# A different order for the prologue of a convolution and mixture-of-experts kernel

## The chip, the cores and the metric

The kernel runs on one core of a Trainium2 chip, in float32 with matmuls in fp32r for the large products. The metric is the device time of one execution in microseconds (us).

## The reference

The input `x` holds 64 samples of 32 channels by 512 positions. Per sample, a grouped convolution along the positions (4 groups of 8 channels, 9 taps, padding 4) is followed by a per-sample, per-channel context term and a bias. Its output goes as 2048 tokens of 512 through a dense layer and through 8 experts of rank 16 of which the router picks two. The input is added at the end.

```python
out  = conv(x, weight, groups=4, pad=4)                        # 64 x 32 x 512
out  = out + (c @ c_weight.T)[:, :, None] + bias[None, :, None]
res  = out @ W_base.T + b_base                                 # 512 x 512
probs = softmax(out @ W_gate.T)                                # 8 experts
route = the two largest probs, divided by their sum, else 0
h    = einsum('bnd,erd->bner', out, A) * route                 # 8 x 16
y    = x + res + einsum('bner,eor->bno', h, B)
```

## The kernel before, in words

The 64 samples make 16 tiles of 4 samples, so that a tile's 128 partitions are (sample, channel). The 512 positions are split into 4 phases `ph` of 128, position = 4 q + ph. For each tile k:

- VectorE turns the tile in 32x32 blocks (`turn`, L383) and then into the windows of the convolution (`window`, L388). GpSimd adds `b_base` to `x` in place (L176), once the turn has read it.
- TensorE convolves (`convolve`, L205): 96 matmuls of 32x32 weights, over 128 columns for tiles 0 and 1 alone and over 256 for pairs of tiles after that. The result lies in four banks of PSUM, `conv_ps`. ScalarE adds the context, `ctx_T`, while it copies the tile to SBUF (`keep_conv`, L317, four activations).
- TensorE transposes the tile (`transpose_c`, L215). ScalarE copies it as `c_T` and as a rounded high part `c_hi` (L325, L326), and VectorE computes the rest, `c_lo` (L426).
- `low_rank` (L222) multiplies `c_T` by A and the gate, side by side in `ag_T`. VectorE routes (`route`, L397 to L411, with ScalarE's exponential L334 in the middle), giving `hw`, which is transposed (L228) and split in two again (L339, L431).
- `base_hi` and `base_lo` (L237, L240, L246) are the dense layer, twelve matmuls from the parts of the tile and of W. `experts` (L251 to L254) adds B's product in the same bank, VectorE adds `x` and SP's queue stores.

Each engine's queue is written out by hand, and semaphores carry counts: `prep_done` counts TensorE's preparatory results in order, `prep_kept` ScalarE's copies of them, `prep_lo` VectorE's low parts, `taps_step` the steps on the taps. A count names a step by its place, so when the order changes, the counts waited for change with it.

The prologue prepares the weights and runs the first tiles. Loads are issued from three queues: SP loads x 0, W in four, then the other x tiles. ScalarE's queue loads the taps four times, once for each sample's 32 partitions, and then A. GpSimd's queue, after it has built the identity and the ones, loads `cond`, the context weights, a repeated bias, the gate, B and the repeated `b_base`. VectorE lays the taps out for the 12 positions of three blocks: a copy into a zero-padded tile (L453), four shifted copies (L457), and three block transposes into `conv_lhs` (L461). TensorE transposes A (L259), `cond` and the context weights (L262, L263) and the gate (L266), multiplies for the context (L270, L271), convolves tile 0, and transposes W by phase (L187). Each phase of W lands in a bank of PSUM that isn't otherwise used yet, `w_ps`. ScalarE makes the high part (L330), VectorE the low part (L436). ScalarE reorders B (L362), TensorE transposes it (L194) and it is split in two (L365, L440). After convolution 2 (tiles 2 and 3) the loop over k from 1 to 15 begins with `low_rank(1)`. In it TensorE does low rank k, experts k - 1, the transposes of k + 1, base products k, and every second time the convolution of the next pair.

The order of TensorE's work in the prologue, as it stands in the code:

```python
convolve(0); transpose_w(0); transpose_w(1); transpose_c(0)
transpose_w(2); transpose_w(3); low_rank(0); base_hi(0)
convolve(1); base_lo(0); transpose_hw(0); transpose_b()
transpose_c(1); convolve(2)
```

VectorE's queue after `window(0)`: four low parts of W, `c_lo(0)`, `turn(1)`, `window(1)`, `route(0)`, `turn(2)`, `window(2)`, the low part of `hw`, `turn(3)`, `window(3)`, the low part of B, `c_lo(1)`.

Of the kernel before, what the change touches and what calls it, by code (L numbers as in the profile page):

```python
# [11 lines left out]
P = 128  # L12
# [8 lines left out]
def build(nc, x, cond, bias, conv_w, ctx_w, w_base, b_base, w_gate, lora_a, lora_b, out):  # L21
# [7 lines left out]
    PH = 4  # L29
# [9 lines left out]
    PADW = PH * BLK + PH  # L39
# [13 lines left out]
    with ExitStack() as ctx:  # L53
# [42 lines left out]
        taps_pad = sb("taps_pad", [P, CG, PADW])  # L96
        taps_win = sb("taps_win", [P, BLK, PH, PH, CG])
# [15 lines left out]
        w_ps = [y_ps[0][:, :], y_ps[1][:, :], conv_ps[:, 0, :], conv_ps[:, 1, :]]  # L113
# [20 lines left out]
        TAP_STEPS = 9  # L134
# [3 lines left out]
        @block.sync  # L138
        def _(sp):
            def load_x(k):  # L140
                sp.dma_start(x_sb[:, k, :], x_rows[k]).then_inc(x_loaded[k], 16)

            def store(k):
                sp.wait_ge(out_ready, k + 1)
                sp.dma_start(out_rows[k], out_sb[k % OUTS][:, :]).then_inc(stored[k % OUTS], 16)

            load_x(0)
            for ob in range(OB):
                sp.dma_start(w_nat[:, ob, :], w_rows[:, ob, :]).then_inc(w_loaded[ob], 16)
            for k in range(1, TILES):  # L150
                load_x(k)
            for k in range(TILES):
                store(k)
            for r in range(OUTS):
                sp.wait_ge(stored[r], 16 * (TILES // OUTS))

        @block.gpsimd
        def _(pool):
            pool.memset(ident[:, :], 0.0).then_inc(ident_step, 1)
            pool.wait_ge(ident_step, 1)  # L160
            pool.affine_select(out=ident[:, :], in_=ident[:, :], compare_op=ALU.not_equal, fill=1.0, base=0,
                               pattern=[[-1, P]], channel_multiplier=1).then_inc(ident_step, 1)
            pool.wait_ge(ident_step, 2)
            pool.memset(ones[:, :], 1.0).then_inc(preset, 1)
            pool.wait_ge(preset, 1)
            pool.dma_start(cond_nat[:, :], cond).then_inc(ctx_loaded, 16)
            pool.dma_start(ctxw_nat[:, :], ctx_w).then_inc(ctx_loaded, 16)
            bias_src = bias.rearrange("(a g s o) -> a g s o", a=1, g=G, s=1).to_broadcast([1, G, PH, CG])
            pool.dma_start(bias_rep[:, :, :, :], bias_src).then_inc(ctx_loaded, 16)
            pool.dma_start(gate_nat[:, :], w_gate).then_inc(gate_loaded, 16)  # L170
            pool.dma_start(b_nat[:, :, :, :], lora_b.rearrange("e (p ob) r -> p e (ob r)", ob=OB)).then_inc(b_loaded, 16)
            pool.dma_start(b_bc[:, :], b_base.rearrange("(a o) -> a o", a=1).to_broadcast([P, OUT])).then_inc(bb_loaded, 16)
            pool.wait_ge(bb_loaded, 16)
            for k in range(TILES):
                pool.wait_ge(turned, k + 1)
                pool.tensor_tensor(x_sb[:, k, :], x_sb[:, k, :], b_bc[:, :], ALU.add).then_inc(biased, 1)  # L176

        @block.tensor
        def _(pe):
# [10 lines left out]
            def transpose_b():  # L190
                pe.wait_ge(b_ordered, 1)
                pe.wait_ge(prep_lo, 2)
# [37 lines left out]
            def base_hi(k):  # L230
# [3 lines left out]
                for ph in range(PH):  # L234
                    if k == 0:
                        pe.wait_ge(prep_kept, 5 + ph)
# [20 lines left out]
            pe.wait_ge(a_loaded, 16)  # L257
            for ph in range(PH):
                last = pe.transpose(trans_ps[:, ph * P:(ph + 1) * P], a_ph[:, :, ph], ident[:, :])  # L259
            last.then_inc(prep_done, 1)  # L260
# [3 lines left out]
            pe.wait_ge(gate_loaded, 16)  # L264
            for ph in range(PH):
                last = pe.transpose(y_ps[1][:, ph * E:(ph + 1) * E], gate_ph[:, :, ph], ident[0:E, 0:E])  # L266
            last.then_inc(prep_done, 1)
            pe.wait_ge(prep_kept, 2)
# [17 lines left out]
            base_lo(0)  # L286
            transpose_hw(0)
            transpose_b()
            transpose_c(1)
# [17 lines left out]
        def _(act):  # L307
            for t in range(T):
                act.dma_start(taps_nat[t * CH:(t + 1) * CH, :, :], conv_w).then_inc(taps_loaded, 16)  # L309
            act.dma_start(a_nat[:, :], lora_a.rearrange("e r l -> (e r) l")).then_inc(a_loaded, 16)  # L310
# [17 lines left out]
            def keep_w_hi(ph):  # L328
                act.wait_ge(prep_done, 5 + ph)
                act.copy(w_hi[:, ph, :], w_ps[ph]).then_inc(prep_kept, 1)  # L330
# [11 lines left out]
            act.copy(ag_T[:, :, 0:ER], trans_ps[:, :].rearrange("q (ph e) -> q ph e", ph=PH)).then_inc(prep_kept, 1)  # L342
            act.wait_ge(prep_done, 2)
            act.copy(cond_T[:, :], low_ps[:, 0:N])
            cw = low_ps[:, N:N + CH].rearrange("d (g s o) -> d g s o", g=G, s=1).to_broadcast([COND, G, PH, CG])
            act.copy(ctxw_rep[:, :, :, :], cw).then_inc(prep_kept, 1)
            act.wait_ge(prep_done, 3)
            act.copy(ag_T[:, :, ER:ER + E], y_ps[1][:, 0:PH * E].rearrange("q (ph e) -> q ph e", ph=PH)).then_inc(prep_kept, 1)
            act.wait_ge(prep_done, 4)
            act.copy(ctx_T[:, :], low_ps[:, 0:N]).then_inc(prep_kept, 1)  # L350
            act.wait_ge(prep_kept, 4)
# [12 lines left out]
            act.wait_ge(prep_done, 9)  # L364
            act.copy(b_hi[:, :].rearrange("k (p ob) -> k ob p", ob=OB),  # L365
                     b_ps.rearrange("k (ob p) -> k ob p", ob=OB)).then_inc(prep_kept, 1)
            keep_c(1)
# [11 lines left out]
        def _(dve):  # L379
# [41 lines left out]

            def keep_c_lo(k):
# [11 lines left out]
            def keep_w_lo(ph):  # L434
                dve.wait_ge(prep_kept, 5 + ph)
                dve.tensor_tensor(w_lo[:, ph, :], w_ps[ph], w_hi[:, ph, :].bitcast(F32), ALU.subtract).then_inc(prep_lo, 1)  # L436

            def keep_b_lo():
                dve.wait_ge(prep_kept, 9)
# [5 lines left out]
            dve.memset(taps_pad[:, :, :], 0.0).then_inc(taps_step, 1)  # L445
# [5 lines left out]
            dve.wait_ge(taps_loaded, 16 * T)  # L451
# [3 lines left out]
            for ph in range(PH):  # L455
                src = taps_pad[:, :, PH - 1 - ph:PH - 1 - ph + BLK * PH].rearrange("o c (a b) -> o a b c", a=BLK)
                dve.tensor_copy(taps_win[:, :, ph, :, :], src).then_inc(taps_step, 1)  # L457
            turn(0)
            dve.wait_ge(taps_step, 6)
            for a in range(BLK):  # L460
                dve.transpose(conv_lhs[:, a, :, :, :].rearrange("p g h o -> p h g o"),  # L461
                              taps_win[:, a, :, :, :].rearrange("o h b c -> o (h b c)")).then_inc(taps_step, 1)
            window(0)
            for ph in range(PH):
                keep_w_lo(ph)
            keep_c_lo(0)

            turn(1)
            window(1)
# [5 lines left out]
            window(3)  # L475
            keep_b_lo()
            keep_c_lo(1)
# [35 lines left out]
```

## Time and profile before

| | |
|---|---|
| median of 3 runs | 123.44 us (122.6 to 123.9) |
| the profiled execution | 123.01 us, of which its span 121.2 |
| TensorE matmul | 107.0 us busy, 88% |
| TensorE weight loads | 83.8 us, 69% |
| VectorE | 79.4 us, 65% |
| ScalarE | 49.8 us, 41% |
| GpSimd | 25.1 us, 21% |
| HBM read, written | 6.13 MB, 4.19 MB |

The profiled execution's time is 1.8 us longer than its span, and 0.4 us below the median. The busy shares are averages over a prologue of some 29 us, in which TensorE often waits, and a loop in which it doesn't. What can be read for one part is only to be had from stretches and from the chain of waits, which follows the work that ended last back to what released it.

### The profile page before, as it was taken

Reading aid. Unit: us, or ns where it says so; the run is one execution under the profiler, and the core shown is the slowest. Engines: PE = TensorE matmul, PEld = TensorE weight load, DVE = VectorE, ACT = ScalarE, POOL = GpSimd, SP = SyncE. Lnnn points to the kernel's source line nnn. Section 1 sums busy time; section 2 is a strip of 40 time slices with the busy share of each in tenths; the row PEclk is TensorE's granted clock in tenths of the full one; section 3 lists DMA queues with packets and bytes.
Section 4 is the critical chain, followed back from the end, with each engine's and each line's share of the span. In section 5 each row is a group of like instructions: output and inputs, shape, how many; then the busy total and the mean of one; then the engine's idle time right before and its main releaser. Section 6 shows DMA issues by size and latency. Waiting matters only on the chain.

```text
span 121.2 us, 3352 instructions
## 1 busy us (share of the span) xinstructions
PE 107.0 (88%) x1346; PEld 83.8 (69%) x1346; DVE 79.4 (65%) x242; ACT 49.8 (41%) x140; POOL 25.1 (21%) x29
## 2 busy tenths in 40 slices
PE   0049994859999999999999999999999999999990
PEld 0038892647886778778877887788768786888860
DVE  1090069997799378938894879487957792645641
ACT  0403580673553345434543554254426451645000
POOL 6900402363130402140214012401340030000000
PEclk9999999999999999999999999999999999999999
DMA  3999993000020202020202020202020202021122
GB/s 109 318 393 314 390 387 119 5 0 5 0 89 11 80 3 87 0 92 0 87 5 87 0 87 8 87 0 92 0 92 0 87 0 92 0 87 48 39 92 87
DMA packets 5823, 10.53 MB, mean 87 GB/s; under 512 B 904, under 2 KB 920, under 8 KB 5808
## 3 DMA queue, kind: packets, MB, share of 16 engines
q1 hardware_dynamic: 5184, 9.44, 21.4%
q0 software_dynamic: 288, 0.59, 1.7%
q10 hardware_dynamic: 336, 0.30, 0.8%
q8 instruction: 10, 0.16, 0.6%
q14 instruction: 5, 0.04, 0.1%
HBM read 6.13 MB, written 4.19 MB: 85 GB/s over the span
## 4 chain that ended last, share of the span: by engine, by line
PE 83%; DVE 5%; DMA 4%; ACT 4%; ACTq 1%; issue 1%
PE conv_ps L205 15%; PE low_ps L222 13%; PE y_ps L246 12%; PE y_ps L237 12%; PE y_ps L240 12%; PE trans_ps L215 6%; DMA a_nat<-in_L_ffn_A_dram 4%; PE y_ps L254 3%; PE y_ps L251 3%; PE y_ps L252 3%; DVE x_turn L383 2%; PE y_ps L187 2%; ACTq L309 1%; PE low_ps L228 1%; DVE win L388 1%; DVE w_lo L436 1%
## 5 line engine op out<-in xcount | busy, mean ns | idle before, releaser
L176 POOL TENSOR_TENSOR x_sb<-x_sb,b_bc 128x512 f32<-128x512 f32 x16 | 20.4, 1277 | 71.8 <-DVE x_turn L383 65.3
L317 ACT ACTIVATE conv_sb<-conv_ps,ctx_T 128x128 f32<-128x128 f32 x64 | 18.3, 372 | 21.1 <-PE conv_ps L205 21.1
L237 PE MATMUL y_ps<-w_hi,c_hi 128*128 128x512 f32 x64 | 26.6, 415 | 0.0
L240 PE MATMUL y_ps<-w_lo,c_hi 128*128 128x512 f32 x64 | 25.3, 395 | 0.0
L205 PE MATMUL conv_ps<-win,conv_lhs 32*32 32x256 f32 (+1 forms) x864 | 18.6, 376 | 2.7 <-DVE win L388 2.7
L222 PEld LDWEIGHTS low_ps<-ag_T,c_T 128*128 128x128 f32 x128 | 15.9, 190 | 4.8 <-issue 4.8
L246 PE MATMUL y_ps<-w_hi,c_lo 128*128 128x512 f32 x64 | 18.9, 417 | 0.0
L222 PE MATMUL low_ps<-ag_T,c_T 128*128 128x136 f32 x128 | 18.7, 289 | 0.0
L383 DVE STREAM_TRANSPOSE x_turn<-x_sb 128x512 f32<-128x512 f32 x16 | 17.7, 1103 | 0.0
L205 PEld LDWEIGHTS conv_ps<-win,conv_lhs 32*32 32x32 f32 x864 | 11.8, 106 | 8.3 <-DVE win L388 3.4
L240 PEld LDWEIGHTS y_ps<-w_lo,c_hi 128*128 128x128 f32 x64 | 12.1, 188 | 2.3
L237 PEld LDWEIGHTS y_ps<-w_hi,c_hi 128*128 128x128 f32 x64 | 12.0, 188 | 2.3
L246 PEld LDWEIGHTS y_ps<-w_hi,c_lo 128*128 128x128 f32 x64 | 10.8, 189 | 3.0 <-issue 0.2
L397 DVE COPY logits<-low_ps 128x8 f32<-128x8 f32 x16 | 2.4, 148 | 14.6 <-PE low_ps L222 14.6
L325 ACT COPY c_T<-trans_ps 128x512 f32<-128x512 f32 x16 | 9.4, 589 | 5.4 <-PE trans_ps L215 5.4
L334 ACT ACTIVATE expo<-logits,neg_max 128x8 f32<-128x8 f32 x16 | 4.8, 301 | 16.2 <-DVE neg_max L399 16.2
L388 DVE STREAM_TRANSPOSE win<-x_turn 128x512 f32<-128x512 f32 x16 | 11.2, 701 | 0.1
L420 DVE TENSOR_TENSOR out_sb<-y_ps,x_sb 128x512 f32<-128x512 f32 x16 | 10.6, 660 | 1.0 <-PE y_ps L254 1.0
L426 DVE TENSOR_TENSOR c_lo<-trans_ps,c_hi 128x512 fp32r<-128x512 f32 x16 | 10.9, 681 | 0.0
L339 ACT CAST hw_hi<-low_ps 128x128 fp32r<-128x128 f32 x16 | 4.3, 268 | 14.7 <-PE low_ps L228 14.7
L215 PE MATMUL trans_ps<-ident,conv_sb 128*128 128x128 f32 x64 | 9.9, 279 | 0.0
L215 PEld LDWEIGHTS trans_ps<-ident,conv_sb 128*128 128x128 f32 x64 | 8.3, 145 | 1.9
(70 smaller groups left out, 105.5 us busy)
## 6 DMA issues: line engine op xcount, KB each, us to landing
x_sb<-in_x_dram SPq DMA_DIRECT2D x16, 256.0 KB, 8.0
out_dram<-out_sb SPq DMA_DIRECT2D x16, 256.0 KB, 2.0
w_nat<-in_L_ffn_W_base_dram SPq DMA_DIRECT2D x4, 256.0 KB, 4.0
a_nat<-in_L_ffn_A_dram ACTq DMA_DIRECT2D x1, 256.0 KB, 5.0
b_nat<-in_L_ffn_B_dram POOLq DMA_DIRECT2D x1, 256.0 KB, 6.9
b_bc<-in_L_ffn_b_base_dram POOLq DMA_DIRECT2D x1, 256.0 KB, 7.1
taps_nat<-in_L_cond_weight_dram ACTq DMA_DIRECT2D x4, 9.0 KB, 3.3
cond_nat<-in_cond_dram POOLq DMA_DIRECT2D x1, 32.0 KB, 3.9
```

Source lines behind the costliest of these rows:

```text
L176: pool.tensor_tensor(x_sb[:, k, :], x_sb[:, k, :], b_bc[:, :], ALU.add).then_inc(biased, 1)
L205: last = pe.matmul(conv_ps[g * 32:(g + 1) * 32, t, 0:many * Q], conv_lhs[rows, a, g, :, :], win[rows, first:first + many, g, a:a + Q], sta ...
L215: last = pe.transpose(trans_ps[:, s * P:(s + 1) * P], conv_sb[k % 2][:, s, :], ident[:, :])
L222: last = pe.matmul(low_ps[:, 0:ER + E], c_T[k % 2][:, ph, :], ag_T[:, ph, :], start=(ph == 0), stop=(ph == PH - 1))
L237: pe.matmul(y[:, :], hi[:, ph, :], w_hi[:, ph, :], start=(ph == 0), stop=False)
L240: pe.matmul(y[:, :], hi[:, ph, :], w_lo[:, ph, :], start=False, stop=False)
L246: pe.matmul(y[:, :], lo[:, ph, :], w_hi[:, ph, :], start=False, stop=False)
L317: last = act.activation(conv_sb[k % 2][:, t, :], conv_ps[:, t, place * Q:(place + 1) * Q], ACT.Identity, bias=ctx_T[:, T * k + t:T * k + t ...
L383: dve.transpose(x_turn[k % 2][:, :, :], x_sb[:, k, :].rearrange("p (qb q ph) -> p qb ph q", qb=QB, ph=PH)).then_inc(turned, 1)
L388: dve.transpose(win[:, k, :, 1:1 + Q], x_turn[k % 2][:, :, :].rearrange("p s (g c) -> p g s c", g=G)).then_inc(windowed, 1)
L420: dve.tensor_tensor(out_sb[k % OUTS][:, :], y_ps[k % 2][:, :], x_sb[:, k, :], ALU.add).then_inc(out_ready, 1)
L426: dve.tensor_tensor(c_lo[k % 2][:, :, :].rearrange("q ph (tg o) -> q ph tg o", o=CG), src, hi, ALU.subtract).then_inc(c_lo_ready, 1)
```

## The change

Loads move between queues. SP's queue loads x 0 and x 1 ahead of W, and A after W. ScalarE's queue loads the taps in one DMA, whose source is the 32 rows repeated four times from outside, then `cond`, the context weights, the bias and the gate. GpSimd's queue keeps B and `b_base`, so these are issued first there.

The padded copy of the taps goes away. The window tile is cleared and one copy with four shifted destinations fills it.

TensorE does the context first, then convolution 0, then A, W 0 to 2, the transposes of tile 0, the gate, convolution 1, W 3, and low rank 0. `w_ps` changes so that no phase of W uses the convolution's banks. Tile 0's context is added by VectorE (`first_conv`). B is reordered by GpSimd instead of ScalarE. The tile-1 transposes move ahead of B's. On VectorE `turn(1)` and `window(1)` move ahead of the first result, and the last low part of W behind `c_lo(0)`.

```diff
-        w_ps = [y_ps[0][:, :], y_ps[1][:, :], conv_ps[:, 0, :], conv_ps[:, 1, :]]
+        w_ps = [low_ps[:, :], y_ps[0][:, :], y_ps[1][:, :], y_ps[1][:, :]]
...
+        W_AT, GATE_AT, B_AT = (4, 5, 6, 8), 7, 9
...
             load_x(0)
+            load_x(1)
             for ob in range(OB):
                 sp.dma_start(w_nat[:, ob, :], w_rows[:, ob, :]).then_inc(w_loaded[ob], 16)
-            for k in range(1, TILES):
+            sp.dma_start(a_nat[:, :], lora_a.rearrange("e r l -> (e r) l")).then_inc(a_loaded, 16)
+            for k in range(2, TILES):
                 load_x(k)
...
-            pool.dma_start(cond_nat[:, :], cond).then_inc(ctx_loaded, 16)
-            pool.dma_start(ctxw_nat[:, :], ctx_w).then_inc(ctx_loaded, 16)
-            bias_src = bias.rearrange("(a g s o) -> a g s o", a=1, g=G, s=1).to_broadcast([1, G, PH, CG])
-            pool.dma_start(bias_rep[:, :, :, :], bias_src).then_inc(ctx_loaded, 16)
-            pool.dma_start(gate_nat[:, :], w_gate).then_inc(gate_loaded, 16)
             pool.dma_start(b_nat[:, :, :, :], lora_b.rearrange("e (p ob) r -> p e (ob r)", ob=OB)).then_inc(b_loaded, 16)
             pool.dma_start(b_bc[:, :], b_base.rearrange("(a o) -> a o", a=1).to_broadcast([P, OUT])).then_inc(bb_loaded, 16)
+            pool.wait_ge(b_loaded, 16)
+            pool.tensor_copy(b_ob[:, :, :, :], b_nat[:, :, :, :].rearrange("p e ob r -> p ob e r")).then_inc(b_ordered, 1)
...
-                pe.wait_ge(prep_lo, 2)
+                pe.wait_ge(prep_lo, 4)
...
             convolve(0)
+            pe.wait_ge(a_loaded, 16)
+            for ph in range(PH):
+                last = pe.transpose(trans_ps[:, ph * P:(ph + 1) * P], a_ph[:, :, ph], ident[:, :])
+            last.then_inc(prep_done, 1)
+            pe.wait_ge(prep_kept, 2)
             transpose_w(0)
+            transpose_w(1)
+            transpose_w(2)
             pe.wait_ge(prep_kept, 3)
-            transpose_w(1)
             transpose_c(0)
-            transpose_w(2)
+            pe.wait_ge(prep_lo, 1)
+            pe.wait_ge(gate_loaded, 16)
+            for ph in range(PH):
+                last = pe.transpose(low_ps[:, ph * E:(ph + 1) * E], gate_ph[:, :, ph], ident[0:E, 0:E])
+            last.then_inc(prep_done, 1)
+            convolve(1)
+            pe.wait_ge(prep_lo, 3)
             transpose_w(3)
+            pe.wait_ge(prep_kept, GATE_AT)
             low_rank(0)
-            pe.wait_ge(prep_lo, 1)
+            pe.wait_ge(prep_lo, 2)
             base_hi(0)
-            convolve(1)
             base_lo(0)
             transpose_hw(0)
+            transpose_c(1)
             transpose_b()
-            transpose_c(1)
             convolve(2)
...
-            for t in range(T):
-                act.dma_start(taps_nat[t * CH:(t + 1) * CH, :, :], conv_w).then_inc(taps_loaded, 16)
-            act.dma_start(a_nat[:, :], lora_a.rearrange("e r l -> (e r) l")).then_inc(a_loaded, 16)
+            taps = conv_w.rearrange("(a o) i k -> a o (i k)", a=1).to_broadcast([T, CH, CG * TAPS])
+            act.dma_start(taps_nat[:, :, :], taps).then_inc(taps_loaded, 16)
+            act.dma_start(cond_nat[:, :], cond).then_inc(ctx_loaded, 16)
+            act.dma_start(ctxw_nat[:, :], ctx_w).then_inc(ctx_loaded, 16)
+            bias_src = bias.rearrange("(a g s o) -> a g s o", a=1, g=G, s=1).to_broadcast([1, G, PH, CG])
+            act.dma_start(bias_rep[:, :, :, :], bias_src).then_inc(ctx_loaded, 16)
+            act.dma_start(gate_nat[:, :], w_gate).then_inc(gate_loaded, 16)
...
-            keep_conv(0)
             keep_w_hi(0)
             keep_w_hi(1)
+            keep_w_hi(2)
             keep_c(0)
-            keep_w_hi(2)
+            act.wait_ge(prep_done, GATE_AT)
+            act.copy(ag_T[:, :, ER:ER + E], low_ps[:, 0:PH * E].rearrange("q (ph e) -> q ph e", ph=PH)).then_inc(prep_kept, 1)
             keep_w_hi(3)
+            keep_conv(1)
             exponentials(0)
-            keep_conv(1)
-            act.wait_ge(b_loaded, 16)
-            act.copy(b_ob[:, :, :, :], b_nat[:, :, :, :].rearrange("p e ob r -> p ob e r")).then_inc(b_ordered, 1)
             keep_hw_hi(0)
+            keep_c(1)
...
+            def first_conv():
+                dve.wait_ge(conv_done, 1)
+                dve.wait_ge(prep_kept, 2)
+                add = ctx_T[:, 0:T].unsqueeze(2).to_broadcast([P, T, Q])
+                dve.tensor_tensor(conv_sb[0][:, :, :], conv_ps[:, :, 0:Q], add, ALU.add).then_inc(conv_kept, 1)
...
-            dve.memset(taps_pad[:, :, :], 0.0).then_inc(taps_step, 1)
+            dve.memset(taps_win[:, :], 0.0).then_inc(taps_step, 1)
...
-            dve.tensor_copy(taps_pad[:, :, PH - 1:PH - 1 + TAPS], taps_nat[:, :, :]).then_inc(taps_step, 1)
+            shifted = taps_win[:, :].rearrange("o (ph m c) -> o ph m c", ph=PH, c=CG)[:, :, 0:TAPS, :]
+            dve.tensor_copy(shifted, taps_nat[:, :, :].rearrange("o c (s k) -> o s k c", s=1).to_broadcast([P, PH, TAPS, CG])
+                            ).then_inc(taps_step, 1)
+            turn(0)
             dve.wait_ge(taps_step, 2)
-            for ph in range(PH):
-                src = taps_pad[:, :, PH - 1 - ph:PH - 1 - ph + BLK * PH].rearrange("o c (a b) -> o a b c", a=BLK)
-                dve.tensor_copy(taps_win[:, :, ph, :, :], src).then_inc(taps_step, 1)
-            turn(0)
-            dve.wait_ge(taps_step, 6)
...
             window(0)
-            for ph in range(PH):
+            turn(1)
+            window(1)
+            first_conv()
+            for ph in range(3):
                 keep_w_lo(ph)
             keep_c_lo(0)
-
-            turn(1)
-            window(1)
+            keep_w_lo(3)
             route(0)
```

## Rows read from the trace of the kernel before

**Rows 1.** One stretch: busy us of PE, PEld, DVE, ACT, POOL, granted clock, DMA share, GB/s.

```profile
33.80:46.20 12.40, 12.40 (x154) 9.64 (x154) 9.36 (x29) 5.56 (x18) 2.55 (x2) 1.00 0.13 48
```

**Rows 2.** The chain of waits, 0 to 48 us: start us, us, what it is.

```profile
13.23 1.91 PE y_ps L187 x8
...
19.40 1.00 DVE x_turn L383
...
21.19 1.50 PE conv_ps L205 x78
...
24.77 1.10 DVE x_turn L383
...
25.90 0.72 DVE win L388
...
26.66 2.13 PE conv_ps L205 x88
...
28.79 1.12 PE low_ps L222 x8
...
33.03 0.93 PE y_ps L246 x4
```

**Rows 3.** The timeline up to 16 us: start us, us, engine, line, operation, idle before.

```profile
6.22 0.97 DVE L457 COPY taps_win<-taps_pad 128x96 f32<-128x96 f32 x4
...
8.11 0.66 DVE L461 STREAM_TRANSPOSE conv_lhs<-taps_win 128x128 f32<-128x128 f32 x3
...
8.75 0.37 PE L262 MATMUL low_ps<-ident,cond_nat 64*128 64x64 f32 x1
...
11.06 2.17 PE L205 MATMUL conv_ps<-win,conv_lhs 32*32 32x128 f32 x96
...
15.72 1.12 PE L187 MATMUL conv_ps<-ident,w_nat 128*128 128x128 f32 x8
```

**Rows 4.** The timeline, 13 to 25 us: ScalarE and VectorE.

```profile
13.33 1.14 ACT L317 ACTIVATE conv_sb<-conv_ps,ctx_T 128x128 f32<-128x128 f32 x4 [1.96 <-PE conv_ps L205]
...
14.35 0.60 ACT L330 CAST w_hi<-y_ps 128x512 fp32r<-128x512 f32 x1
...
18.72 0.68 DVE L426 TENSOR_TENSOR c_lo<-trans_ps,c_hi 128x512 fp32r<-128x512 f32 x1
...
21.41 0.30 ACT L334 ACTIVATE expo<-logits,neg_max 128x8 f32<-128x8 f32 x1 [3.44 <-DVE neg_max L399]
...
22.51 1.09 DVE L383 STREAM_TRANSPOSE x_turn<-x_sb 128x512 f32<-128x512 f32 x1
...
23.73 0.64 ACT L362 COPY b_ob<-b_nat 128x512 f32<-128x512 f32 x1
```

**Rows 5.** The timeline up to 5 us, the issues of some loads.

```profile
1.98 0.69 POOL L166 DMA_DIRECT2D cond_nat<-in_cond_dram  x1 [0.30 <-POOL ones L164]
...
3.18 0.60 POOL L169 DMA_DIRECT2D bias_rep<-in_fside_S_dram  x1
...
4.29 0.93 POOL L171 DMA_DIRECT2D b_nat<-in_L_ffn_B_dram  x1
```

**Rows 6.** The taps' tile: its load's durations, first and last start; times to landing.

```profile
L309 ACTq DMA_DIRECT2D taps_nat<-in_L_cond_weight_dram x4: 413/442/448, 0.7 to 2.1; - x4
...
DMA to landing us min/median/max: 2.5/3.3/3.8
```

**Rows 7.** The chain of waits: the load of A.

```profile
2.60 4.98 DMA a_nat<-in_L_ffn_A_dram
```

**Rows 8.** The page: GB/s in 40 slices, queue 10 with packets and MB, an issue with its landing.

```profile
GB/s 109 318 393 314 390 387 119 5 0 5 0 89 11 80 3 87 0 92 0 87 5 87 0 87 8 87 0 92 0 92 0 87 0 92 0 87 48 39 92 87
...
q10 hardware_dynamic: 336, 0.30, 0.8%
...
b_nat<-in_L_ffn_B_dram POOLq DMA_DIRECT2D x1, 256.0 KB, 6.9
```

**Rows 9.** The DMA issues: KB each, median us from issue to landing.

```profile
bias_rep<-in_fside_S_dram POOLq DMA_DIRECT2D x1, 0.5 KB, 5.4
```

More of the change, by code:

```diff
@@ L38, in build @@
     OB = OUT // P
-    PADW = PH * BLK + PH
     NOBODY = -3.0e38
@@ L256, in _ @@
             pe.wait_ge(ident_step, 2)
-            pe.wait_ge(a_loaded, 16)
-            for ph in range(PH):
-                last = pe.transpose(trans_ps[:, ph * P:(ph + 1) * P], a_ph[:, :, ph], ident[:, :])
-            last.then_inc(prep_done, 1)
             pe.wait_ge(ctx_loaded, 48)
@@ L263, in _ @@
             pe.transpose(low_ps[:, N:N + CH], ctxw_nat[:, :], ident[0:CH, 0:CH]).then_inc(prep_done, 1)
-            pe.wait_ge(gate_loaded, 16)
-            for ph in range(PH):
-                last = pe.transpose(y_ps[1][:, ph * E:(ph + 1) * E], gate_ph[:, :, ph], ident[0:E, 0:E])
-            last.then_inc(prep_done, 1)
-            pe.wait_ge(prep_kept, 2)
+            pe.wait_ge(prep_kept, 1)
             pe.wait_ge(preset, 1)
@@ L346, in _ @@
             act.copy(ctxw_rep[:, :, :, :], cw).then_inc(prep_kept, 1)
+            act.wait_ge(prep_done, 2)
+            act.copy(ctx_T[:, :], low_ps[:, 0:N]).then_inc(prep_kept, 1)
             act.wait_ge(prep_done, 3)
[L348 to L351, printed above, removed]
-            keep_conv(0)
+            act.copy(ag_T[:, :, 0:ER], trans_ps[:, :].rearrange("q (ph e) -> q ph e", ph=PH)).then_inc(prep_kept, 1)
             keep_w_hi(0)
             keep_w_hi(1)
+            keep_w_hi(2)
             keep_c(0)
-            keep_w_hi(2)
+            act.wait_ge(prep_done, GATE_AT)
+            act.copy(ag_T[:, :, ER:ER + E], low_ps[:, 0:PH * E].rearrange("q (ph e) -> q ph e", ph=PH)).then_inc(prep_kept, 1)
             keep_w_hi(3)
+            keep_conv(1)
             exponentials(0)
-            keep_conv(1)
-            act.wait_ge(b_loaded, 16)
-            act.copy(b_ob[:, :, :, :], b_nat[:, :, :, :].rearrange("p e ob r -> p ob e r")).then_inc(b_ordered, 1)
             keep_hw_hi(0)
-            act.wait_ge(prep_done, 9)
+            keep_c(1)
+            act.wait_ge(prep_done, B_AT)
             act.copy(b_hi[:, :].rearrange("k (p ob) -> k ob p", ob=OB),
                      b_ps.rearrange("k (ob p) -> k ob p", ob=OB)).then_inc(prep_kept, 1)
-            keep_c(1)
             keep_conv(2)
@@ L450, in _ @@
             dve.memset(ranked[:, :, :], NOBODY)
-            dve.wait_ge(taps_loaded, 16 * T)
+            dve.wait_ge(taps_loaded, 16)
             dve.wait_ge(taps_step, 1)
-            dve.tensor_copy(taps_pad[:, :, PH - 1:PH - 1 + TAPS], taps_nat[:, :, :]).then_inc(taps_step, 1)
+            shifted = taps_win[:, :].rearrange("o (ph m c) -> o ph m c", ph=PH, c=CG)[:, :, 0:TAPS, :]
+            dve.tensor_copy(shifted, taps_nat[:, :, :].rearrange("o c (s k) -> o s k c", s=1).to_broadcast([P, PH, TAPS, CG])
+                            ).then_inc(taps_step, 1)
+            turn(0)
             dve.wait_ge(taps_step, 2)
-            for ph in range(PH):
-                src = taps_pad[:, :, PH - 1 - ph:PH - 1 - ph + BLK * PH].rearrange("o c (a b) -> o a b c", a=BLK)
-                dve.tensor_copy(taps_win[:, :, ph, :, :], src).then_inc(taps_step, 1)
-            turn(0)
-            dve.wait_ge(taps_step, 6)
+            blocks = taps_win[:, 0:PH * BLK * PH * CG].rearrange("o (ph a b) -> o a ph b", ph=PH, a=BLK)
             for a in range(BLK):
-                dve.transpose(conv_lhs[:, a, :, :, :].rearrange("p g h o -> p h g o"),
-                              taps_win[:, a, :, :, :].rearrange("o h b c -> o (h b c)")).then_inc(taps_step, 1)
+                dve.transpose(conv_lhs[:, a, :, :, :].rearrange("p g h o -> p h g o"), blocks[:, a, :, :]).then_inc(taps_step, 1)
             window(0)
-            for ph in range(PH):
+            turn(1)
+            window(1)
+            first_conv()
+            for ph in range(3):
                 keep_w_lo(ph)
             keep_c_lo(0)
-            turn(1)
-            window(1)
+            keep_w_lo(3)
             route(0)
@@ L475, in _ @@
             window(3)
+            keep_c_lo(1)
             keep_b_lo()
-            keep_c_lo(1)
             for k in range(1, TILES):
```

15 lines of the change are left out of this document (6 added, 9 removed).

## The prediction

> **What bounds the kernel now.** I read the stretches first, to find where the kernel can be shortened at all. From 28.8 us on TensorE has no idle time: the stretch of two tiles shown is fully busy for its 12.4 us, and the five like it that follow up to 107.6 are the same [rows 1]. Nothing after the third convolution changes in order, so the time ahead of the first low-rank product of the loop, at 28.79, is all that the edit can move, and a microsecond there is a microsecond of the result.
>
> The chain of waits, read next, shows what sets that point [rows 2]: tile 1's turn at 19.40 and the window behind it, then convolution 1 (21.19), and at the end of the prologue turn and window of tile 3 (24.77, 25.90), which release convolution 2 at 26.66. From 19.40 the bound is thus VectorE's queue. The timeline shows what stands before it [rows 3]: the small transposes at 8.75 wait for the bias load, then come ScalarE's copies, the context matmuls and convolution 0 at 11.06. Eight transposes of W take 1.91 at 13.23 and 1.12 at 15.72 [rows 2, 3]: TensorE ran at 1.2 GHz before about 15.5 and at 2.4 GHz after. Convolution 0 took 2.1, convolution 1, as large, 1.5.
>
> **The change, from convolution 0 on.** Call its start S (now 11.06). TensorE, in the new order: convolution 0, 2.1; four transposes of A and four of W 0, 0.95 each (half of the 1.91); W 1, 0.75, taken as half at each clock, since S + 4.4 is where the clock rose before; W 2, 0.56 (half of the 1.12); tile 0's transposes and the gate's four, between nothing and 0.56 each, together 0.8, as they have fewer or equal rows; convolution 1, 1.5; W 3, 0.56; low-rank 0, 1.1. Sum: 9.3 [rows 2, 3]. Wholly at the higher clock from W 0 on it would be 0.6 less, and 1.2 more if W 1, W 2, tile 0 and the gate all stay at the lower one.
>
> What has to be ready beside it: the first tile's result, now one VectorE add of 128x512 from PSUM, is bounded by the 0.68 of the low part and the 1.14 of ScalarE's four; at either price it ends at S + 3.3, before its transposes at S + 5.4. ScalarE: W's high parts at 0.6 each end at S + 6.0, tile 0's two copies at S + 7.1, the gate copy at S + 7.3, before low-rank 0 at S + 8.2 (two full copies of 0.6 for tile 0, and 0.2 for the gate's 128x32) [rows 4]. VectorE's low parts 1 and 2 end by S + 6.8, before W 3 at S + 7.65. Tile 1's turn and window, 1.8, which stood on the path from 19.40, are issued ahead of the first tile's result and are done by then. The extra wait ahead of W 3 (three low parts) therefore costs nothing here; queued behind it are low-rank 0 and the whole base product.
>
> W's last low part ends at S + 9.5 (high part from S + 8.25, 0.6, low part 0.68). ScalarE is then in tile 1's four activations (1.14, S + 8.85 to S + 10.0), so the exponential, which routing needs at S + 9.8, runs at S + 10.0 to 10.3; that new order costs 0.2. Now from the exponential's end (21.71) to turn 2 (22.51) is 0.8, and a turn with its window is 1.85 (24.77 to 26.62), so window 2 ends at S + 13.0. TensorE's base products, twelve at 0.23, with the hw transpose end at S + 12.2, its high part at S + 12.65: covered. Then the low part, turn 3 and window 3 as now, 24.56 to 26.66, 2.1: convolution 2 starts at **S + 15.1** [rows 2, 4]. Against 26.66, the gain is **11.56 − S**. With S unmoved that is 0.5: the reordering alone gives little, because A and gate transposes and convolution 1 now stand ahead of low-rank 0 where VectorE's tile-1 work stood. All the rest hangs on S.
>
> **S.** Convolution 0 needs the taps, window 0 and the context product. The bias load landed at 3.18 + 5.4 = 8.6, and convolution 0 began 2.5 later; with the gate transposes gone ScalarE's copies still stand between, so S is the landing of the last context load + 2.5 [rows 3, 5, 9].
>
> The three context loads now stand behind the taps on ScalarE's queue. Its 336 packets are 128 rows of taps, 128 rows of A, and 5 completions on each of 16 engines [rows 8]. The four taps loads [rows 6], two rows and a completion per engine each, landed from 0.74 + 2.5 = 3.24 to 2.1 + 3.8 = 5.9 (the shortest landing read as the first's, the longest as the last's): 0.89 per short load, 0.30 per packet. A, eight rows and a completion per engine, landed 1.7 after, at 7.58 [rows 7]: 0.18 per packet, of which 0.084 is its own 2 KB at 390 GB/s over 16 engines. For 288 bytes this leaves 0.11.
>
> How the engines share one load whose source has 4 as its outermost count, the trace doesn't show for this queue: 8 rows each at best, 32 on each of four at worst. The nearest row is the bias load, also with a 4 outermost: half a kilobyte took 5.4, where a 9 KB taps load took 3.3. That leans to the narrow split, weakly, since its queue differs. I take 32. The taps then land at 3.24 + 30 x 0.11 = 6.5, cond, context weights and bias behind them on the same rings at 6.5 + 3 x 0.89 = 9.2, and S = 11.7. VectorE is not late: one copy in place of five (four of the five took 0.97; taken 0.4), turn 1.1, three block transposes 0.66, window 0.7 end at 9.4. The larger memset lies before the taps land.
>
> The Trainium skill, DMA: Bandwidth & Descriptors (Rules for kernel authors), says that a DMA uses at most as many engines as its outermost dimension allows, and names a leading broadcast of c copies as one that is held to c engines. It speaks against this change; by it the 32 holds, without it the sum would be that of the first rival.
>
> POOL's queue loses four loads, so B and the base bias are issued at 1.98 instead of 4.29 [rows 5]. Their 512 KB take 1.3 us of all engines at 390 GB/s, now while the context loads are under way: 0 to 1.3 on S, taken 0.2, since the paces above were measured while POOL's small loads shared the engines, and those are gone from its queue. GpSimd's copy of B starts near 1.98 + 6.9 = 8.9 [rows 8] and is needed at S + 12.3 = 24. ScalarE took 0.64 for it; the trace has no copy by GpSimd, and up to ten times that is covered twice over. Queued behind it is only the add for tile 0, needed near 29.
>
> SP's queue gets x 1 ahead of W, and A behind it. A landed at 7.58 from its own queue; with x 1 and itself in SP's line, 0.67 each at 390 GB/s, it comes at 8.9, or 10.2 with all of B's traffic, W before it. Needed at S + 2.1 = 14. Later x loads slip by one place; the next one turned is tile 2, at 22.
>
> **Sum.** Gain 11.56 − 11.9 = −0.3. The profiled execution took 123.0 (span 121.2 and 1.8 around it), 0.4 under the median of 123.44; so 123.3 beside the one and 123.7 beside the other. I say 123.4. About 1% (1.2 us) is what can be told from no change.
>
> **Rivals.**
> 1. *The rows of the taps are shared by all 16 engines.* Taps at 3.24 + 6 x 0.11 = 3.9, context at 6.6, S = 9.1, gain 2.5: **120.7**. For it: by its packets the taps' former loads of 32 rows and A's of 128 used all 16 engines. Against: neither repeats its source from outside. A would be needed at 11.2, still after its landing.
> 2. *Slower: the queue keeps its short-load pace per packet.* Between the 0.11 and the 0.30 of [rows 6, 7], at 0.20, taps land at 9.2, context at 11.9, S = 14.4, convolution 2 at 29.5, loss 2.8: **126**. It decides against the kernel from a pace of 0.15 on (S = 12.8). The full 0.30 would give 129. For it: that pace was measured on these very tap rows, with SP's queue busy beside it. Against: there a completion came after every second row.
> 3. *A slower clock or a late A:* W and A transposes stay at 1.2 GHz, or A lands after convolution 0. The first adds up to 1.2: **124.5**.
>
> **Chances.** Forecast 0.50; spread over all 16, 0.24; slow pace, 0.16; clock or A, 0.10. The forecast's own range is 121.8 to 124.8: context loads at the stream pace throughout (13 x 0.11) give S = 10.4 and gain 1.2, B's traffic in full costs 1.1. To leave out 2 in 10, the range reaches down to the first rival and up halfway into the second: 120.4 to 125.4. Faster: 0.24 and a sixth of the forecast's 0.50, 0.32. Slower: 0.16, a part of the clock case, a tenth of the forecast, 0.25. Same: 0.43.
>
> **What would show it.** In the profile after: the first tap copy near 6.5 (near 4 for rival 1, past 8 for rival 2); the context transposes near 9.2 and convolution 0 near 11.8; convolution 1 without a VectorE wait; convolution 2 about 15.1 after convolution 0, released by window 3; no idle TensorE from there on. I am wrong if S lies elsewhere, or if a wait for A, for the gate copy or for low parts opens between convolution 0 and low-rank 0.

## The result and the profile after

The changed kernel is slower: 125.29 us in the median (124.99 to 126.16) against 123.44 for the kernel before, a ratio of 1.016 (95% interval 1.012 to 1.020). Ratios leave out each kernel's slow executions (here one of the kernel before, at 126.0), and the traces of five versions below (the changed kernel with the taps in four, the three with the bias on GpSimd's queue, the first with the context on SP's) come from slow ones, in which the matmuls of convolutions 0 and 1 take no longer than in the others. The forecast was 123.4, no change to be told. The time lies at the upper end of its range, but the change is one for the worse.

The chain of waits of the changed kernel, 0 to 31 us: start us, us, what it is.

```profile
3.18 7.86 DMA bias_rep<-in_fside_S_dram
11.17 0.34 PE low_ps L258
...
13.52 2.10 PE conv_ps L205 x95
15.62 1.06 PE trans_ps L269 x4
...
20.22 1.42 PE conv_ps L205 x79
...
25.06 1.09 DVE x_turn L388
...
27.07 1.01 DVE x_turn L388
28.11 0.72 DVE win L393
28.87 2.13 PE conv_ps L205 x90
31.00 1.12 PE low_ps L222 x8
```

The chain no longer begins with A's load [rows 7] but with the bias load, half a kilobyte that takes 7.86 us and lands at 11.04. Convolution 0 starts at 13.45 (11.06 before, [rows 3]), and convolution 2 at 28.87, 15.4 behind it and 2.21 later than the 26.66 of [rows 2]. The prologue thus accounts for 2.2 us, and the ratio says 2.0.

The profiled execution shows more, a span of 124.3 against 121.2. The rest lies at its end: SP's wait for the last stores, in the kernel before and then in the changed one:

```profile
SPq L155 <- DMA out_dram<-out_sb: 1.6, 1, 1.6
```

```profile
SPq L158 <- DMA out_dram<-out_sb: 2.8, 1, 2.8
```

That is 1.2 us more. The last VectorE add ends 1.9 later than before, as the prologue asks. The three other executions of the changed kernel have spans of 123.1 to 123.7, so that the longer wait is probably this one's alone; they have no trace that would show it.

Between convolution 0 and convolution 2 the timeline of the changed kernel agrees with the forecast:

```profile
4.86 0.41 DVE L465 COPY taps_win<-taps_nat 128x288 f32<-128x288 f32 x1 [3.27 <-DMA taps_nat<-in_L_cond_weight_dram]
...
7.96 0.61 POOL L172 COPY b_ob<-b_nat 128x512 f32<-128x512 f32 x1 [4.38 <-DMA b_nat<-in_L_ffn_B_dram]
...
13.45 2.17 PE L205 MATMUL conv_ps<-win,conv_lhs 32*32 32x128 f32 x96
...
15.66 0.69 DVE L431 TENSOR_TENSOR conv_sb<-conv_ps,ctx_T 128x512 f32<-128x512 f32 x1 [6.52 <-PE conv_ps L205]
...
17.33 1.88 PE L187 MATMUL y_ps<-ident,w_nat 128*128 128x128 f32 x8
...
20.15 1.49 PE L205 MATMUL conv_ps<-win,conv_lhs 32*32 32x128 f32 x96
...
22.15 1.09 PE L222 MATMUL low_ps<-ag_T,c_T 128*128 128x136 f32 x8
```

Nothing here waits for A, the gate or a low part. The taps land at 4.8 and their copy takes 0.41, so VectorE has tile 0's windows at 7.4 and tile 1's at 9.1, and then stands idle for 6.5 us until convolution 0 is through. So the taps, which the forecast feared for, are early, and the smallest load of all is late. The rows of the DMA issues (KB each, us to landing) and of the queues of GpSimd and ScalarE (packets, MB, share of 16 engines' span):

```profile
b_nat<-in_L_ffn_B_dram POOLq DMA_DIRECT2D x1, 256.0 KB, 5.9
b_bc<-in_L_ffn_b_base_dram POOLq DMA_DIRECT2D x1, 256.0 KB, 7.8
...
q0 software_dynamic: 160, 0.52, 1.6%
...
q10 hardware_dynamic: 296, 0.10, 0.4%
```

B lands at 1.98 + 5.9 = 7.9, the base bias at 3.02 + 7.8 = 10.8, and the bias load at 11.04 right with it. The 296 packets of ScalarE's queue settle how the taps are dealt out: 128 rows of taps, 64 of cond, 32 of the context weights, 16 pieces of the bias and 8 rows of the gate are 248, which leaves 48 completions. With 16 for each of the five loads there would be 80. With 4 for the taps, 16, 16, 4 for the bias and 8 for the gate there are 48. The taps did go through four engines. The Trainium skill, DMA: Bandwidth & Descriptors (Rules for kernel authors), says that a leading broadcast of c copies keeps a DMA to at most c engines, and by that count the trace agrees.

### The profile page after: what moved, and what is told of

Same layout as the page of the kernel before. It is cut to its first block, busy times and chain, and to the rows that moved or that the text cites. A ratio compares the mean times of both kernels' runs of the same rounds, so it can differ in the third digit from the quotient of the medians.

```text
span 124.3 us, 3346 instructions
## 1 busy us (share of the span) xinstructions
PE 106.4 (86%) x1346; PEld 84.2 (68%) x1346; DVE 79.4 (64%) x239; ACT 48.3 (39%) x135; POOL 23.4 (19%) x26
## 4 chain that ended last, share of the span: by engine, by line
PE 82%; DMA 6%; DVE 5%; ACTq 2%; issue 1%; ACT 1%; DVEq 0%
PE conv_ps L205 14%; PE low_ps L222 13%; PE y_ps L246 11%; PE y_ps L240 11%; PE y_ps L237 11%; DMA bias_rep<-in_fside_S_dram 6%; PE trans_ps L215 5%; PE y_ps L254 3%; PE y_ps L251 3%; PE y_ps L252 3%; PE y_ps L187 2%; DVE x_turn L388 2%; PE low_ps L228 1%; ACTq L314 1%; PE trans_ps L269 1%
## 5 line engine op out<-in xcount | busy, mean ns | idle before, releaser
L240 PE MATMUL y_ps<-w_lo,c_hi 128*128 128x512 f32 x64 | 25.2, 394 | 0.0
L326 ACT ACTIVATE conv_sb<-conv_ps,ctx_T 128x128 f32<-128x128 f32 x60 | 17.2, 373 | 18.8 <-PE conv_ps L205 18.8
L393 DVE STREAM_TRANSPOSE win<-x_turn 128x512 f32<-128x512 f32 x16 | 11.2, 701 | 0.1
L258 PE MATMUL low_ps<-ident,cond_nat 64*128 64x64 f32 x1 | 0.3, 336 | 11.2 <-DMA bias_rep<-in_fside_S_dram 11.2
L343 ACT ACTIVATE expo<-logits,neg_max 128x8 f32<-128x8 f32 x16 | 4.8, 301 | 12.8 <-DVE neg_max L404 12.8
```

What stands on the lines that cost most here:

```text
L240: pe.matmul(y[:, :], hi[:, ph, :], w_lo[:, ph, :], start=False, stop=False)
L326: last = act.activation(conv_sb[k % 2][:, t, :], conv_ps[:, t, place * Q:(place + 1) * Q], ACT.Identity, bias=ctx_T[:, T * k + t:T * k + t ...
L393: dve.transpose(win[:, k, :, 1:1 + Q], x_turn[k % 2][:, :, :].rearrange("p s (g c) -> p g s c", g=G)).then_inc(windowed, 1)
```

## The experiments

Two theories stood against each other. A: the one load of the taps crowds four engines, and the bias load, which uses as few, pays. B: the 512 KB of B and the base bias, issued 2.3 us earlier, slow the small loads. S is the start of convolution 0; every edit is to the changed kernel, and "..." in an edit stands for lines left out, such as the counts waited for. "Ratio" is to the kernel before.

**Taps in four loads.**

```diff
-            act.dma_start(taps_nat[:, :, :], taps).then_inc(taps_loaded, 16)
+            for t in range(T):
+                act.dma_start(taps_nat[t * CH:(t + 1) * CH, :, :], conv_w).then_inc(taps_loaded, 16)
...
```

> The changed kernel with the taps loaded by four DMAs of 32 rows on ScalarE's queue, all else as changed. In the changed kernel the taps landed at 4.8 us on a few engines, cond near 6, the context weights near 8, the bias at 11.0, and convolution 0 started at 13.45. Theory A (the one load of the taps fills the rings of four engines, and the bias, which uses the same few, pays for it): bias lands at 9 to 9.5, convolution 0 at 11.6, time 1.6 to 2 us under the changed kernel, so ratio to the kernel before 1.00. Theory B (B's and the base bias's loads, issued 2.3 us earlier by GpSimd, slow the small loads): bias lands at 11 or a little later, since its issue moves from 3.2 to 3.6, ratio 1.015 to 1.02. Either way convolution 2 starts 15.4 after convolution 0.

Ratio 1.021 (1.015 to 1.026). ScalarE's queue has 356 packets, the 60 more that 16 completions for each of four loads ask for. The bias lands at 10.8, S is 13.2, convolution 2 at 28.5. Spreading the taps over all engines gains nothing in time, so A doesn't account for the loss. The bias load is issued 0.6 later here and lands 0.3 sooner, so a small part for the four engines isn't excluded.

**B and the base bias held until the context has landed.**

```diff
+            pool.wait_ge(ctx_loaded, 48)
             pool.dma_start(b_nat[:, :, :, :], lora_b.rearrange("e (p ob) r -> p e (ob r)", ob=OB)).then_inc(b_loaded, 16)
```

> The changed kernel with one added wait: GpSimd issues B's load and the base bias only when the three context loads have landed. Theory B: without their 512 KB beside it the bias lands at 8 to 9, convolution 0 at 10.5 to 11.5, ratio 0.990 to 1.00. Theory A: the bias still lands at 10.5 or later, ratio 1.01 to 1.016. B then lands near 15 and is needed at 26, so the wait itself costs nothing.

Ratio 0.997 (0.992 to 1.001). One wait brings the kernel back to the time before. Its timeline:

```profile
8.93 0.34 PE L259 MATMUL low_ps<-ident,cond_nat 64*128 64x64 f32 x1 [8.93 <-DMA bias_rep<-in_fside_S_dram]
11.21 2.17 PE L206 MATMUL conv_ps<-win,conv_lhs 32*32 32x128 f32 x96
...
26.91 2.13 PE L206 MATMUL conv_ps<-win,conv_lhs 32*32 32x256 f32 x96 [1.88 <-DVE win L394]
```

The bias lands at 8.80, not 11.04: B's traffic costs 2.24 us, and S and convolution 2 follow by 2.2 and 2.0. The stretches from 5 to 7 and from 7 to 9 us (length, busy us of PE, PEld, DVE, ACT, POOL, granted clock, DMA share, GB/s) show what the engines did. First the changed kernel, then this one:

```profile
5.00:7.00 2.00, 0.00 (x0) 0.00 (x0) 2.00 (x6) 0.71 (x1) 0.00 (x0) 1.00 0.99 302
7.00:9.00 2.00, 0.00 (x0) 0.00 (x0) 1.97 (x3) 0.00 (x0) 0.61 (x1) 1.00 0.98 279
```

```profile
5.00:7.00 2.00, 0.00 (x0) 0.00 (x0) 2.00 (x6) 0.68 (x1) 0.00 (x0) 1.00 0.84 263
7.00:9.00 2.00, 0.07 (x1) 0.10 (x1) 1.97 (x3) 0.00 (x0) 0.00 (x0) 1.00 0.90 340
```

With B's traffic the engines are busy for 98 to 99% of the time and move 279 GB/s from 7 to 9 us; without it they have gaps and move 340. The packets of GpSimd's queue, 1.6% of the changed kernel's span, take 2.0 us of all engines, where their bytes at the 390 GB/s of [rows 8] would take 1.3.

**Only the base bias held.** The same wait, put between B's load and the base bias's.

> The changed kernel with only the base bias's load held until the context loads have landed; B's own load stays early. If it is the bytes that count, the bias load lands half way between 11.0 (both early) and 8.8 (both late), near 9.9, ratio 1.006. If it is B's load with its 256-byte pieces, the bias still lands near 10.5, ratio 1.01 to 1.014.

Ratio 1.002 (0.997 to 1.006). The bias lands at 9.1, S is 11.5:

```profile
9.24 0.34 PE L259 MATMUL low_ps<-ident,cond_nat 64*128 64x64 f32 x1 [9.24 <-DMA bias_rep<-in_fside_S_dram]
...
11.52 2.17 PE L206 MATMUL conv_ps<-win,conv_lhs 32*32 32x128 f32 x96
```

Of the 2.24 us, 1.9 come back with the base bias alone held. The reverse, B held and the base bias early, wasn't run. Neither expectation is met: it is not by bytes (half and half), nor is it B with its 256-byte pieces. In the changed kernel B has landed at 7.9, before the context weights, and it is the base bias, landing at 10.8, that is still under way when the bias load is next on its queue.

**The new order of work with the old queues.** SP: x 0, W, x 1 and on; ScalarE: four taps loads, A; GpSimd: cond, context weights, bias, gate, B, base bias.

> The new order of the work on every engine with the loads on the queues of the kernel before (taps in four, A behind them on ScalarE's queue; context, gate and B on GpSimd's). By the prediction's sum convolution 0 starts at 11.0 and convolution 2 at 15.1 to 15.4 after it, 26.2 to 26.4, so the gain is 0.2 to 0.5 us: ratio 0.996 to 0.999. If the new order itself costs (more waits of TensorE ahead of the first low-rank product), convolution 2 comes later than 26.7 and the ratio is over 1.003.

Ratio 1.0005 (0.997 to 1.004). S is 11.10 and convolution 2 at 26.52: 15.4 behind it and 0.14 ahead of the kernel before. The order of the work neither gains nor costs what can be told; the loss is in the loads.

**The context loads ahead of the taps, B early.**

```diff
-            act.dma_start(taps_nat[:, :, :], taps).then_inc(taps_loaded, 16)
             act.dma_start(cond_nat[:, :], cond).then_inc(ctx_loaded, 16)
...
             act.dma_start(bias_rep[:, :, :, :], bias_src).then_inc(ctx_loaded, 16)
+            act.dma_start(taps_nat[:, :, :], taps).then_inc(taps_loaded, 16)
```

> The changed kernel with the three context loads ahead of the taps on ScalarE's queue, the taps still one load. Theory A: the context loads land by 6 and the context product is done by 8.5; the taps, issued at 2.5 and behind no full ring, land near 6.5 to 7 and let convolution 0 start at 9.5 to 10; ratio 0.975 to 0.985. Theory B: the taps land in the middle of B's traffic, at 8.5 or later, so convolution 0 starts at 11.3 to 13, ratio 1.00 to 1.01.

Ratio 1.031 (1.026 to 1.036). The context is all there at 6.1, and the taps come at 12.9:

```profile
6.20 0.34 PE L258 MATMUL low_ps<-ident,cond_nat 64*128 64x64 f32 x1 [6.20 <-DMA bias_rep<-in_fside_S_dram]
...
12.93 0.41 DVE L465 COPY taps_win<-taps_nat 128x288 f32<-128x288 f32 x1 [11.34 <-DMA taps_nat<-in_L_cond_weight_dram]
```

The lateness goes with the place in the queue, not with the load: whichever of the loads that convolution 0 needs stands last on ScalarE's queue meets B's traffic. Theory B had the sign, but with 8.5 or later for the taps and 1.00 to 1.01 for the ratio far too small a size.

**The same with the taps in four loads.**

> As the kernel with the context loads ahead of the taps and B early, with the taps in four loads of 32 rows in place of one of four copies. There the one taps load took 9.7 us from issue to landing (12.9), and 4.9 with B held. If few engines are what makes it slow inside B's traffic, the four loads land by 9.5, convolution 0 starts at 12.3, ratio 1.005 to 1.01. If B's traffic slows any small load behind it alike, they land at 12 or later, ratio 1.025 to 1.035.

Ratio 1.029 (1.023 to 1.035); the taps' copy starts at 12.8. Inside B's traffic four loads over all 16 engines end as late as one over four. So the four engines are not what makes the loads late, but a part of the wait may be theirs: the last of the four is issued at 4.5 instead of 3.2, and each landed 6.1 to 8.2 us after its issue, where the one load took 9.7.

**The same order, one taps load, B held until both have landed.**

> The context loads ahead of the taps on ScalarE's queue and B held until context and taps have landed; the taps are one load. With B early the context landed at 6.1 and the taps, issued at 3.2, only at 12.9. Theory B: without B's traffic the taps land at 7 to 8, convolution 0 starts at 10 to 10.8 (2.8 after them), convolution 2 at 25.6 to 26.2, ratio 0.988 to 0.994. Theory A (one load on four engines is slow whenever SP's stream is in full flow): the taps land at 10 or later, ratio 1.01 or more.

Ratio 1.005 (1.001 to 1.010). The taps land at 8.1, 4.9 after their issue and 4.8 sooner than with B early. S is 10.8. Theory B gave 7 to 8 and a ratio under 1. The direction holds, and more of the wait stays than was expected.

**The bias on GpSimd's queue ahead of B, and B held.**

```diff
+            pool.dma_start(bias_rep[:, :, :, :], bias_src).then_inc(bias_loaded, 16)
+            pool.wait_ge(ctx_loaded, 32)
+            pool.wait_ge(bias_loaded, 16)
             pool.dma_start(b_nat[:, :, :, :], lora_b.rearrange("e (p ob) r -> p e (ob r)", ob=OB)).then_inc(b_loaded, 16)
...
-            act.dma_start(bias_rep[:, :, :, :], bias_src).then_inc(ctx_loaded, 16)
...
```

> The changed kernel with the bias load issued by GpSimd ahead of all its others (on a semaphore of its own), and B's loads held until the context loads have landed. In the run with B held alone the taps landed at 4.8, cond near 5.5, the bias, last on ScalarE's queue, at 8.8, and convolution 0 began at 11.3. Theory B: on its own queue the bias lands by 5.5, the context weights by 7, convolution 0 starts near 9.4 (7.0 + 2.5) and convolution 2 at 24.9, ratio 0.983 to 0.988. Theory A (the four engines that took the taps are behind whatever the queue): the bias still lands at 8 or later, ratio 0.995.

Ratio 0.988 (0.983 to 0.993). The last context load lands at 7.45, S is 9.8, convolution 2 at 25.8:

```profile
7.54 0.34 PE L264 MATMUL low_ps<-ident,cond_nat 64*128 64x64 f32 x1 [7.54 <-DMA ctxw_nat<-in_L_cond_c_weight_dram]
...
25.78 2.13 PE L210 MATMUL conv_ps<-win,conv_lhs 32*32 32x256 f32 x96 [1.88 <-DVE win L397]
```

That is 0.9 us ahead of the kernel before, which alone would give 0.993. So it is faster than both kernels, and by how much is known less well than the interval says.

**The same with the taps in four loads.**

> As the kernel with the bias on GpSimd's queue and B held, with the taps in four loads. Theory A: spread over all engines the later small loads come sooner, ratio 0.005 lower than with one taps load. Theory B: three more issues of 0.46 us on ScalarE's queue and the taps at 6.2 instead of 4.8 make cond and the context weights 0.7 to 1.3 later, ratio 0.005 to 0.01 higher.

Ratio 1.002 (0.998 to 1.005), 0.014 worse: three issues more push the context weights from 7.45 to 8.74. Convolution 2 starts at 26.8, 1.0 us later, which accounts for 0.008. Here the one broadcast load, narrow as it is, does better than four.

**The bias on GpSimd's queue, B early behind it.**

> The changed kernel with the bias load alone moved to the front of GpSimd's queue, B's loads right behind it as early as in the changed kernel. In the changed kernel the context weights landed at 8.0 and the bias at 11.0. If the bias load's place at the end of ScalarE's queue is what costs, the last context load lands at 8, convolution 0 starts at 10.5, ratio 0.993 to 0.997. If B's traffic costs wherever the loads stand, the last lands at 9 or later and the ratio is 1.00 or more.

Ratio 0.993 (0.990 to 0.996). The last context load lands at 6.8, earlier than expected, since the bias is out of the queue before B's traffic starts. But now another load meets that traffic:

```profile
9.22 2.17 PE L208 MATMUL conv_ps<-win,conv_lhs 32*32 32x128 f32 x96
...
13.15 1.13 PE L273 MATMUL trans_ps<-ident,a_nat 128*128 128x128 f32 x4 [1.76 <-DMA a_nat<-in_L_ffn_A_dram]
```

A, seventh on SP's queue, lands at 13.1, and TensorE stands for 1.8 us behind convolution 0. In this execution convolution 2 starts only at 26.9, later than in the kernel before, which doesn't fit the ratio; whether A came sooner in the faster ones no trace shows.

**A version meant to beat both.** The context loads on SP's queue, B held.

```diff
             load_x(0)
+            sp.dma_start(cond_nat[:, :], cond).then_inc(ctx_loaded, 16)
+            sp.dma_start(ctxw_nat[:, :], ctx_w).then_inc(ctx_loaded, 16)
             load_x(1)
...
             act.dma_start(taps_nat[:, :, :], taps).then_inc(taps_loaded, 16)
+            act.dma_start(bias_rep[:, :, :, :], bias_src).then_inc(bias_loaded, 16)
             act.dma_start(gate_nat[:, :], w_gate).then_inc(gate_loaded, 16)
...
```

> A version meant to beat both: cond and the context weights on SP's queue between x 0 and x 1, the taps (one load) and then the bias and the gate on ScalarE's queue, B's loads held until the context loads have landed. In the run with the bias on GpSimd's queue the last context load landed at 7.45, convolution 0 began at 9.9. If what the small loads wait for is their place in a queue and B's large packets, cond and weights land by 5 to 5.5, the bias near 6, convolution 0 starts at 8.5 and convolution 2 at 24.4, ratio 0.975 to 0.983. If the four engines that took the taps hold back whatever comes after, the bias lands at 7.5 or later and the ratio is 0.988 or more. If A, now later on SP's queue, becomes the bound, TensorE waits behind convolution 0 and the ratio lies between.

Ratio 0.983 (0.979 to 0.988), the context there at 4.7 and S at 7.1, far sooner than expected. The bias directly behind the four-engine taps load was not held back. Convolution 2 starts only at 25.2, 18.1 behind S, where the changed kernel took 15.4. The timeline names two stalls:

```profile
4.80 0.34 PE L264 MATMUL low_ps<-ident,cond_nat 64*128 64x64 f32 x1 [4.80 <-DMA bias_rep<-in_fside_S_dram]
...
9.60 1.13 PE L275 MATMUL trans_ps<-ident,a_nat 128*128 128x128 f32 x4 [0.34 <-DMA a_nat<-in_L_ffn_A_dram]
...
14.07 1.47 PE L210 MATMUL conv_ps<-win,conv_lhs 32*32 32x128 f32 x94
...
17.57 0.40 PE L210 MATMUL conv_ps<-win,conv_lhs 32*32 32x128 f32 x2 [2.03 <-issue]
```

A is a little late, and then TensorE rests for 2.03 us in the midst of a convolution whose operands are all there.

**The later x tiles held until convolution 1 is done.**

```diff
             for k in range(2, TILES):
+                if k == 6:
+                    sp.wait_ge(conv_done, 2)
                 load_x(k)
```

> The version with the context loads on SP's queue (ratio 0.983) and one more wait: SP issues x 6 and later tiles only when convolution 1 is done. In that version TensorE stood still for 2.0 us ahead of the last two matmuls of convolution 1, with nothing awaited that the profile shows, while SP's stream kept the DMA engines full and one 16 KB packet of the instruction queue went through. If it waited for its own instructions behind that stream, the stall is gone or under 0.4 us with the engines free from 13 us on, convolution 2 starts at 23.2 to 23.6 instead of 25.2, ratio 0.965 to 0.972. If the stall has another cause it stays at 2 us, convolution 2 stays at 25, ratio 0.98 to 0.987. The held tiles are first needed at 37 us.

Ratio 0.981 (0.977 to 0.986), the same as without the wait. The stall in convolution 1 is gone:

```profile
11.20 1.13 PE L277 MATMUL trans_ps<-ident,a_nat 128*128 128x128 f32 x4 [2.63 <-DMA a_nat<-in_L_ffn_A_dram]
...
15.53 1.49 PE L212 MATMUL conv_ps<-win,conv_lhs 32*32 32x128 f32 x96
...
24.25 2.13 PE L212 MATMUL conv_ps<-win,conv_lhs 32*32 32x256 f32 x96 [1.88 <-DVE win L399]
```

Convolution 2 was expected at 23.2 to 23.6. In this execution A landed at 11.15 instead of 9.56, though nothing ahead of it was edited, and its wait (2.63 against 0.34) took all that the other stall gave back. Of the 0.97 by which convolution 2 is earlier, 0.7 are an earlier S, 6.4. B's first load was issued at 4.6 here, ahead of A's at 4.9; without the hold it was issued at 5.3, behind it. A hold of B until A has landed wasn't tried.

## Why the prediction was wrong, point by point

**The bound and what can be gained.** Right. TensorE is without idle time from 28.87 on, and the 2.21 us by which convolution 2 moved are what the ratio shows.

**From convolution 0 to convolution 2.** Forecast 15.1, measured 15.4 in the changed kernel, 15.4 with the order alone and 15.3 with the taps in four. The sum up to low-rank 0 was 9.3, and it ended 9.8 after S: the four gate transposes took 0.57, and the clock rose later. The eight transposes of W 1 and W 2 took 1.7 from 17.33 on, near the 1.91 of the slower eight in [rows 2], where 1.31 was forecast. The single transposes get shorter only from about S + 5.4 on, instead of S + 4.4. The granted clock reads 1.00 in both stretches, so the two levels, 1.2 and 2.4 GHz, are read from these durations alone. The stated gain of 0.5 for the order alone was 0.14. First result by VectorE: 0.69, under no wait. GpSimd's copy of B: 0.61, no cost. The price of the waits that the change adds was nothing, as said.

**S, the step that failed.** Forecast 11.9, measured 13.45. The term that made the kernel slower is that of B's traffic beside the context loads, taken as 0.2 us and measured as 2.24. The terms, all on the loads:

- The taps at 6.5 were priced too high: 4.8. The split over four engines, taken as likelier, was right; the pace of 0.11 us per packet was not. From the landing of 3.24 that the forecast began with, 30 packets at 0.11 are 3.3 us, and 1.6 were used.
- The three context loads at 3 x 0.89 were priced too low. From the taps to the bias there are 6.2 us, and 4.0 with B held. The 0.89 came from loads of three packets per engine. By the rows, cond has five, the context weights three, larger ones, and the bias five on each of four engines.
- B's traffic was the term that decided: 0 to 1.3 was the range, 0.2 was taken, and 2.24 is what holding it gave back. The upper end came from its bytes at 390 GB/s. Even this bound was too low: holding the base bias, half of the bytes, gave back 1.9 of the 2.24, and unheld it and the bias load landed together. How the engines share their turns between such loads was not measured by itself, so why the price is higher than the bytes stays open.

These are -1.65, +1.3 and +2.0, together 1.7, where 1.55 was measured. The taps' error hid about half of the other two: S was missed by so little partly by luck.

So the mechanism that the forecast priced at 0.2 was the one that made the kernel slower. The second rival had the right sign and the right place, the last context load, but the wrong cause: a pace of 0.20 per taps packet would have delayed the taps as well, and they were early. The first rival (all engines) is excluded by the packet count. The third, A late, did not happen in the changed kernel, where A landed at 3.8 + 8.5 = 12.3 and was used at 15.6; it appeared once S was early.

**What moved with it.** In the kernel before, GpSimd's queue issued the four small loads ahead of B. B's load was under way from 4.29 on, but behind them on the same queue: the bias landed at 8.6, B at 4.29 + 6.9 = 11.2. The change split the queues, and with that it lost an order that no semaphore expressed.

## What to carry to other kernels

When small loads leave a queue, look at what moves up behind them: a large transfer that had come after now comes beside. Here 512 KB, 1.3 us by their bytes, cost the last small load needed 2.2 us when it was the bias and 4.8 when it was the taps. So price such a neighbour by a landing beside it, not by its size, and try holding it with a semaphore until what the first compute needs has landed. When one load becomes early, list the next one due with its own queue place, since here the later gains uncovered A or a stall that had been hidden.

## What the runs showed of the hardware that was not expected

TensorE stood still for 0.2 to 2.0 us ahead of the last two matmuls of convolution 1 in seven of the versions, with nothing awaited that the profile shows. The view of the DMA queues from 14 to 18 us in the version with the context on SP's queue (packets, MB, share of the engines):

```profile
q1 hardware_dynamic: 840, 1.53, 101.4%
q0 software_dynamic: 7, 0.02, 1.8%
q8 instruction: 1, 0.02, 1.5%
```

The engines are full with SP's stream, and one 16 KB packet of the instruction queue goes through in that stretch. With the later x tiles held, the stall was 0, and the held stream is the only edit between the two. That alone says little, as A's late landing moved TensorE's work as well, and the changed kernel, both versions with the context ahead of the taps and B early, and the one with B early behind the bias had no such stall either, without a hold.

The times of that packet say more. In each of the seven versions the last two matmuls start 1.3 to 1.4 us after it has ended: at 17.57 after 16.24 with the context on SP's queue, at 19.27 after 17.94 with B held alone. In the kernels that didn't stall it had ended at least 1.5 us ahead of them (at 19.67 for matmuls at 21.35 in the changed kernel). With the later tiles held it ended at 14.51, 1.7 us sooner than without, although TensorE was 1.5 us further behind. All this fits a TensorE that waits for its own instructions behind the loads. No record says what the packet holds, so that part is argued, not shown.
